# A new order of events, new fillers and a second clearing engine in an eight-core attention and experts kernel

## The chip, the cores and the metric

The program runs on all 8 cores of one Trainium2 chip, one launch, no traffic between the cores. The metric is the device time of the slowest core in microseconds; the median of several executions is compared. A core has TensorE (PE, its weight load is PEld), VectorE (DVE), ScalarE (ACT), GpSimd (POOL) and SyncE (SP, here only for transfers). Each engine runs its own list of instructions in order; semaphores join them.

## The reference, cut to what matters

```python
# x: (4, 512, 128)
def ffn(x):                                # called twice, the same weights
    x = x + mla_attention(rmsnorm(x))      # 16 heads of 8, latent of 64, rope, causal softmax
    return x + moe(rmsnorm(x))             # 4 experts of 512, argmax gate, relu
def attn(x):                               # cosine similarity of all rows
    return softmax(x @ x.T / (norms * norms.T)) @ x + x
x = x + 0.5 * ffn(layernorm(x))
x = x + attn(layernorm(x))
x = x + 0.5 * ffn(layernorm(x))
```

## The kernel before

Two cores share a batch of 512 tokens. The first `ffn` is computed by both for all 512 tokens, in two passes of 256 queries, items 0 and 1; the middle attention for all 512; the last `ffn` only for the core's own 256 tokens, every other one, item 2 (`LAST`). So the causal limit of item 2 differs between the cores of a pair and comes as data.

A pass goes: projections and rope; for each of 4 head groups the scores of the queries (`max` units), whose row maximum DVE takes (L1463), `nmax` (L1476, L1478, the split of the maxima), `T_MAX` (PE turns them, DVE adds them to the queries, L1485), then scores again, keys by queries (`score` units, PE L1230), exponentials on ACT (L799) into `pT`, the keys that a query may not see cleared by POOL (L668 in items 0 and 1; `later_keys`, L688, in item 2), and `SUM` (PE L1056, keys times values). `T_OUT`, `T_O`, `WO`, `T_X2`, `LOGIT`, `FROW`, `CHOSEN` are the short chain to the experts. The experts are 16 chunks of the hidden width: `HIDDEN` (L934 to L936, three products), relu on ACT (L892), `second` (L1248, four products into one sum); `mask` (DVE L1565) prepares an expert's input. `finish` (L1574) adds the residual. Items 0 and 1 share one stretch of code: item 1's attention overlaps item 0's chain, and the two expert loops follow each other. Setup pieces (`first`, `high`: the first expert weights split in two parts on DVE and ACT; `OWN`, `idle`, `gate`, `wq`) are spread over the first attention.

What sets the order is one text, `MERGE`, L193. Each letter takes the next event of one stream (f front, q query, m maxima, t turned maxima, s scores, p sums, c chain, e experts, g placing of queries and keys, and so on), a digit a setup event. `SCHEDULE` is the result, and every engine walks through it and issues what it has to do for each event. So a changed letter moves an event on all engines at once. `score_banks` and `work_banks` hand out the PSUM banks in the same order, 3 pairs for `max` and `score`, 2 or 3 single ones for the rest, so banks move with the order too.

Fillers: `WARM` gives, for an event, a number of products of 128x512 in bf16 (`keep_warm`, PE L1188) whose result is overwritten. They are issued after the wait for the event's bank and before the event's own waits. The loop over `work` events calls `keep_warm` only where the event is not a sum of an odd group and not a second part of an even one:

```python
summed = [sums_of(item, g) for g in range(NG)]
if not any(k in names[g % 2 == 0:] for g, names in enumerate(summed)):
    pe.wait_ge(*w_free[i].at(0, use - 1))
    keep_warm((what, k, item), W[i])
```

So the entries for `SUM10`, `SUM11`, `SUM01`, `SUM21`, `SUM30` and `SUM31` issue nothing.

In item 2 a group has 4 score units: 0 and 1 (two head pairs, 3 key tiles each), 2 and 3 (the same pairs, the last key tile). `later_keys` on POOL clears a unit by a multiplication in int32 with `own_keep`, two instructions for units 0 and 1, one for units 2 and 3. `SUM30` waits for both of units 0 and 1 of group 3, `SUM31` for 2 and 3, through `own_causal`.

## Time and profile before

| | us |
|---|---|
| median of 3 runs | 216.76 (215.28 to 216.87) |
| the profiled execution | 215.21 |
| its span, slowest core (7) | 213.5 |
| outside the span | 1.7 |
| spans of the other cores | 209.4 (core 4), 212.5 to 213.2 |
| PE busy | 181.2 (85%), 1387 products, 153 of them fillers |
| DVE busy | 118.5 (55%) |
| ACT busy | 92.1 (43%) |
| POOL busy | 52.0 (24%) |

The stages of core 7: first projections to 25 us, row maxima of items 0 and 1 to 66, scores of item 1 beside item 0's chain to 92, both expert loops to 125, middle attention and the front of item 2 to 156, attention of item 2 to 186, its chain to 195, its experts to 211. A line of a timeline gives the start, the duration from first to last of the merged instructions, engine, line, operation, written and read tiles, count, and in brackets the idle time before and what ended it. The granted clock is 1.00 at 2.4 GHz and 0.50 at 1.2 GHz.

### The profile page before, as it was taken

What the parts mean: (1) busy time and instruction counts of PE and PEld (TensorE: products, weight loads), DVE (VectorE), ACT (ScalarE), POOL (GpSimd) and SP (SyncE); (2) the same over time, 40 slices, a digit from 0 to 9 for tenths busy, and PEclk for the clock granted to TensorE, in tenths of its full rate; (3) what the DMA queues carried; (4) which work ended last, traced back from release to release, by engine and by line L of the source; (5) the groups of instructions that cost most, each with busy time, mean ns of one, the idle gap of its engine ahead of it and who ended that gap; (6) DMA issues with size and microseconds to landing.
All of it is one profiled execution on the core that took longest, in us unless ns stands there. A gap on an engine that the chain in (4) does not pass through costs nothing. (4 is left out here: it accounts for less than half of the span.)

```text
span 213.5 us, 3879 instructions; the slowest of 8 cores (209.4 to 213.5 us)
## 1 busy us (share of the span) xinstructions
PE 181.2 (85%) x1387; PEld 118.5 (56%) x1387; DVE 118.5 (55%) x467; ACT 92.1 (43%) x173; POOL 52.0 (24%) x126
## 2 busy tenths in 40 slices
PE   2999798478986999899999999877898997677994
PEld 1543465223443445569979966644543645344994
DVE  4449498997877343442544136275779783136110
ACT  3052729300226569556536625221443637412452
POOL 7780001700323215400201021014000546620000
PEclk9999999758999699999999999999999999999799
DMA  2599000000000000000000000000000000000000
GB/s 61 119 185 297 18 0 0 2 0 5 0 0 0 3 0 5 0 3 0 0 3 2 0 3 0 0 0 3 0 0 2 2 3 0 3 0 0 3 0 25
DMA packets 3770, 3.97 MB, mean 19 GB/s; under 512 B 1572, under 2 KB 3240, under 8 KB 3496
## 3 DMA queue, kind: packets, MB, share of 16 engines
q1 hardware_dynamic: 3752, 3.74, 7.2%
q8 instruction: 11, 0.18, 0.3%
...
HBM read 3.60 MB, written 0.13 MB: 17 GB/s over the span
## 5 line engine op out<-in xcount | busy, mean ns | idle before, releaser
L799 ACT ACTIVATE pT<-score 128x768 f32<-128x768 f32 (+2 forms) x40 | 30.4, 814 | 30.9 <-PE score L1230 30.9
L1248 PE MATMUL score<-w,hid 128*128 128x128 f32 x192 | 31.1, 286 | 0.5 <-ACT hid L892 0.2
L1463 DVE CUSTOM_DVE_ANT_0 score<-score,mask_q 128x128 f32<-128x128 f32 (+3 forms) x64 | 29.2, 522 | 3.7 <-PE score L1211 3.6
L1188 PE MATMUL work<-mask_q,ident_b 128*128 128x512 bf16 x99 | 28.6, 426 | 0.4 <-DVE own_rest L1348 0.4
L1248 PEld LDWEIGHTS score<-w,hid 128*128 128x128 f32 x192 | 26.1, 196 | 1.3 <-ACT hid L892 1.3
L892 ACT ACTIVATE hid<-work,b 128x256 f32<-128x256 f32 x38 | 17.9, 474 | 18.8 <-PE work L936 18.8
L668 POOL TENSOR_SCALAR_AFFINE_SELECT pT<-pT 128x256 f32<-128x256 f32 x32 | 13.0, 437 | 34.6 <-ACT pT L799 34.6
L1211 PE MATMUL score<-ks,qs 32*128 32x256 f32 (+3 forms) x96 | 16.6, 433 | 3.5 <-DVE row_max L1463 2.0
L1056 PE MATMUL work<-pT,v 128*32 128x256 f32 (+3 forms) x320 | 17.3, 343 | 2.3 <-POOL pT L668 1.2
L1463 DVE CUSTOM_DVE_ANT_0 score<-score,own_mask 128x512 f32<-128x512 f32 (+1 forms) x32 | 17.0, 588 | 3.9 <-PE score L1211 3.9
L688 POOL TENSOR_TENSOR pT<-pT,own_keep 128x128 int32<-128x128 int32 (+1 forms) x24 | 12.4, 547 | 25.7 <-ACT pT L799 25.7
L1188 PE MATMUL score<-mask_q,ident_b 128*128 128x512 bf16 x54 | 14.6, 385 | 4.3 <-DVE row_max L1463 4.2
L1188 PEld LDWEIGHTS work<-mask_q,ident_b 128*128 128x128 bf16 x99 | 10.1, 109 | 12.0 <-issue 5.0
L934 PE MATMUL work<-xe,w 128*128 128x256 f32 x38 | 14.5, 381 | 0.7 <-DVE xe_low L1565 0.7
L1211 PEld LDWEIGHTS score<-ks,qs 32*128 32x128 f32 x96 | 7.6, 192 | 13.2 <-issue 7.5
L1230 PE MATMUL score<-qs,ks 32*128 32x256 f32 (+3 forms) x160 | 11.7, 314 | 2.4 <-ACT pT L799 1.3
L1463 DVE DVE_READ_ACCUMULATOR2_ANT row_max<- 128x1 f32 x96 | 13.5, 140 | 0.0
L1565 DVE SCALAR_TENSOR_TENSOR xe<-chosen,n2T_high 128x256 fp32r<-128x256 bf16 x12 | 5.1, 425 | 14.9 <-PE work L936 11.4
L1056 PEld LDWEIGHTS work<-pT,v 128*32 128x32 f32 x320 | 8.5, 112 | 8.2 <-issue 1.6
L1230 PEld LDWEIGHTS score<-qs,ks 32*128 32x128 f32 x160 | 7.8, 189 | 7.8 <-issue 6.1
L935 PE MATMUL work<-xe_low,w 128*128 128x256 f32 x38 | 11.0, 289 | 0.0
L936 PE MATMUL work<-xe,w 128*128 128x256 f32 x38 | 10.9, 287 | 0.0
...
## 6 DMA issues: line engine op xcount, KB each, us to landing
...
```

Of the source, the lines that this page charges most:

```text
L668: ins = pool.affine_select(out=tile, in_=tile, compare_op=ALU.is_ge, fill=0.0, base=0, pattern=[[0, tile.shape[1]], [1, P]], channel_multi ...
L688: ins = pool.tensor_tensor(bits, bits, own_keep[:, 0:n, :].rearrange("p n q -> p (n q)").unsqueeze(1).to_broadcast([P, 2, n * STEP]), ALU. ...
L799: nc.scalar.activation(dst, src, ACT.Exp, scale=SCALE).then_inc(sc_free[i].sem, 1)
L892: nc.scalar.activation(hid[:, c % 4, 0:OWN], W[i][:, 0:OWN], ACT.Relu, bias=b1[:, c:c + 1])\
L934: pe.matmul(bank[:, 0:cols], high, x_high, start=True, stop=False)
L935: pe.matmul(bank[:, 0:cols], high, x_low, start=False, stop=False)
L1056: last = pe.matmul(bank[32 * j:32 * j + 32, q0:q0 + seen], v[:, col:col + 32], pT[:, g % 2, j, at:at + seen], start=(kt == 0 and g % 2 == ...
L1188: pe.matmul(bank[:, :], ident_b[:, :], mask_q[:, :], start=True, stop=True)
L1211: last = pe.matmul(SC[i][:, j, to:to + cols], q_rows[:, (first + qt) * P:(first + qt + 1) * P], k_rows[:, 0:cols], start=True, stop=True)
L1230: last = pe.matmul(SC[i][:, j, at:at + seen], k_rows[:, k0:k0 + P], q_rows[:, base + q0:base + OWN], start=True, stop=True)
L1248: last = pe.matmul(accum_y[:, t * P:(t + 1) * P], hid[:, c % 4, t * P:(t + 1) * P], w2[:, c, :], start=False, stop=(c == NCH - 1 and t == ...
L1463: ins = V_.tensor_tensor_reduce(SC[i][:, j, to:to + cols], SC[i][:, j, to:to + cols], masks[:, T - cols:T], 1.0, LOWEST, ALU.add, ALU.max, ...
```

## The change

The order text is new in nearly all of its parts, with the banks that follow from it. `WARM` is new; counted as issued, fillers go from 153 to 138: item 0 from 68 to 65, item 1 from 51 to 37, item 2 from 34 to 36. In group 3 of item 2, units 1 and 3 (the second head pair) are cleared on DVE instead of POOL, by an AND in int32 with `own_all_bits`, which DVE makes at unit 1; a semaphore of its own, `own_causal_v`, tells PE. Some moves that the text below speaks of: `first` of expert 0 ahead of `u`, `PUT_Q2` and `PUT_K2` without fillers; `gate` and `first` of expert 2 between the maxima ahead of `T_MAX2` of item 0; `T_MAX1` of item 1 ahead of `SUM30` of item 0; `T_O` of item 0 after `score9` of item 1 instead of after `score6`; item 1's `CHOSEN` after `HIDDEN14` of item 0; `rnorm` after `mid_norm`; `LATENT` of item 2 ahead of `norm`.

```diff
--- before.py
+++ after.py
@@ -118,6 +118,12 @@
 def keys_seen(item, qt):
 
     return T // TILES * (qt + 1) if item == LAST else P * (FIRST_TILE[item] + qt + 1)
+
+
+def by_vector(item, unit):
+
+    g, u = divmod(unit, PER_GROUP[item])
+    return item == LAST and g == NG - 1 and u % GROUP == 1
 
 
 def causal_part(item, part):
@@ -191,10 +197,10 @@
 
 
 MERGE = """
-ff1f5qff067qffqqs8qfggggmmtgg3mmumtw2sgmtwgmmmmmmmxmtmtmwxpsmmm4tstmtmmptmttwpspspspsstpttmtsstscsps
-spsscpssspcxspcppcpoccxocpeeeeeeeceeeeeeceececeeceeeceececeeceeeeceeoceeoeeeeeeceeaeceeeeeeeeeeaeeec
-eeeeeeeeeaaefrfarfafaafrfaffffffffffqffqfqqqfffsggggmmgmgmumgtmmmtmgsmtustmmtmspmtpmsmsttpspspsppppp
-ccccccccocoeeeeeeeeeeeceeeceeeeeeeeeeeeeeeeeee
+ff17fq5ff860qffqqqsfggggmmtgg3mmwmtu2mtswggmmmmmmmmtmtpsmm4mwmtstmtmmmpstpttpstspssptpxtxmtsxstsspss
+wcsspcpssspcsppcxcpoccoccpepeeeeeeeeeeeeeeccecceeeeeceeceeceeececcecoeeeeeaoeeeeeeeeceeeeeeeeeeceeee
+eeeeeaeeaeaeffarafarfffarafffffffffffqfqfqqqffgfsgggmmmgmgumgtmmtmsmmtustgmmmptsmtpmsmtsptspsppspppp
+cccccccocoeeceeeeceeeeeeeeceeeeeeeeeeeeeeeeeee
 """
 
 
@@ -257,16 +263,16 @@
 
 
 WARM = {
-    ('max', 4, 0): 1, ('score', 3, 0): 2, ('work', 'HIDDEN1', 0): 3, ('work', 'HIDDEN14', 0): 6,
-    ('work', 'LATENT', 0): 1, ('work', 'PUT_K2', 0): 3, ('work', 'PUT_K3', 0): 2, ('work', 'PUT_Q0', 0): 6,
-    ('work', 'PUT_Q2', 0): 5, ('work', 'SUM10', 0): 20, ('work', 'T_MAX1', 0): 8, ('work', 'T_MAX2', 0): 18,
-    ('work', 'T_MAX3', 0): 3, ('work', 'T_Z', 0): 10, ('max', 1, 1): 1, ('max', 13, 1): 3, ('score', 1, 1): 1,
-    ('work', 'HIDDEN10', 1): 1, ('work', 'LATENT', 1): 6, ('work', 'RROW0', 1): 7, ('work', 'RROW1', 1): 7,
-    ('work', 'SUM11', 1): 37, ('work', 'SUM21', 1): 1, ('work', 'T_MAX3', 1): 7, ('work', 'T_OUT1', 1): 4,
-    ('work', 'T_OWN', 1): 8, ('work', 'V', 1): 6, ('max', 12, 2): 4, ('max', 3, 2): 3, ('max', 5, 2): 2,
-    ('max', 7, 2): 5, ('max', 8, 2): 4, ('score', 6, 2): 1, ('score', 7, 2): 3, ('work', 'CHOSEN', 2): 6,
-    ('work', 'LOGIT', 2): 2, ('work', 'SUM21', 2): 4, ('work', 'SUM30', 2): 12, ('work', 'SUM31', 2): 3,
-    ('work', 'T_O', 2): 1, ('work', 'T_OUT0', 2): 1, ('work', 'WO', 2): 2}
+    ('max', 1, 0): 1, ('max', 6, 0): 7, ('score', 1, 0): 3, ('score', 3, 0): 2, ('work', 'OWN', 0): 4,
+    ('work', 'PUT_Q0', 0): 10, ('work', 'PUT_Q3', 0): 4, ('work', 'SUM10', 0): 25, ('work', 'T_MAX1', 0): 6,
+    ('work', 'T_MAX2', 0): 18, ('work', 'T_MAX3', 0): 1, ('work', 'T_Z', 0): 9, ('max', 13, 1): 3,
+    ('max', 14, 1): 1, ('max', 2, 1): 1, ('score', 15, 1): 1, ('work', 'HIDDEN15', 1): 1,
+    ('work', 'LATENT', 1): 3, ('work', 'PUT_K0', 1): 4, ('work', 'RROW0', 1): 3, ('work', 'SUM31', 1): 13,
+    ('work', 'T_MAX3', 1): 5, ('work', 'T_OWN', 1): 10, ('work', 'T_U1', 1): 5, ('max', 12, 2): 1,
+    ('max', 2, 2): 2, ('max', 3, 2): 3, ('max', 5, 2): 5, ('max', 7, 2): 7, ('score', 10, 2): 1,
+    ('score', 6, 2): 1, ('score', 7, 2): 3, ('score', 8, 2): 1, ('work', 'CHOSEN', 2): 6,
+    ('work', 'LOGIT', 2): 3, ('work', 'SUM01', 2): 5, ('work', 'SUM11', 2): 39, ('work', 'SUM21', 2): 15,
+    ('work', 'SUM30', 2): 11, ('work', 'SUM31', 2): 12, ('work', 'T_O', 2): 3}
 
 
 WORK_AT = work_banks()
@@ -336,6 +342,7 @@
         own_mask = sb("own_mask", [P, T], BF16)
         own_seen = sb("own_seen", [P, STEP], BF16)
         own_keep = sb("own_keep", [P, 2, STEP], I32)
+        own_all_bits = sb("own_all_bits", [P, 2, STEP], I32)
         mid_u = sb("mid_u", [P, NT, D + 1])
         n = sb("n", [P, NT, D])
         stats = sb("stats", [P, NT, 6])
@@ -445,6 +452,7 @@
         dve_step = signal("dve_step")
         causal = signal("causal", NG * GROUP)
         own_causal = sem("own_causal")
+        own_causal_v = sem("own_causal_v")
         own_keep_ready = sem("own_keep_ready")
 
         n_made, mid_u_made = [[signal(f"{name}_by_{engine}", NT // 2) for engine in ("dve", "act")] for name in ("n", "mid_u")]
@@ -706,7 +714,8 @@
                 elif what == "score" and causal_part(item, k % PER_GROUP[item] // GROUP):
                     future_keys(item, k)
                 elif what == "score" and item == LAST:
-                    later_keys(k)
+                    if not by_vector(item, k):
+                        later_keys(k)
                 elif what == "mid_moments":
                     pool.wait_ge(*mid_pow_in.at(0, k + 1))
                     pool.tensor_tensor(mid_out[:, k, :, :].rearrange("p k t -> p (k t)"), mid_in[:, k, :, :].rearrange("p k t -> p (k t)"),
@@ -1125,7 +1134,10 @@
                     g, part = int(name[3]), int(name[4])
                     first = PER_GROUP[item] * g + GROUP * part
                     if item == LAST:
-                        pe.wait_ge(own_causal, first + GROUP)
+                        units = range(first + GROUP)
+                        pe.wait_ge(own_causal, len([unit for unit in units if not by_vector(item, unit)]))
+                        if g == NG - 1:
+                            pe.wait_ge(own_causal_v, part + 1)
                     elif not causal_part(item, part):
                         for i, k in last_of(item, "score", range(first, first + GROUP)):
                             pe.wait_ge(*sc_free[i].at(0, k))
@@ -1477,6 +1489,20 @@
                                       high_bits[:, 0:1].unsqueeze(2).to_broadcast([P, tiles, heads]), ALU.bitwise_and))
                 V_.tensor_tensor(rest, whole, leading, ALU.subtract).then_inc(max_ready.sem, 1)
 
+            def later_keys(unit):
+
+                g, u = divmod(unit, PER_GROUP[LAST])
+                i, k = scores(LAST, "score", unit)
+                pair = GROUP_UNITS[LAST][u][0][0]
+                if u < GROUP:
+                    then(V_.tensor_scalar(own_all_bits[:, :, :], own_seen[:, :].unsqueeze(1).to_broadcast([P, 2, STEP]), 0.0, -1.0, ALU.is_ge, ALU.mult))
+                dve.wait_ge(*sc_free[i].at(0, k))
+                for at, n in OWN_DIAGONALS[u // GROUP]:
+                    bits = pT[:, g % 2, 2 * pair:2 * pair + 2, at:at + n * STEP].bitcast(I32)
+                    ins = V_.tensor_tensor(bits, bits, own_all_bits[:, 0:n, :].rearrange("p n q -> p (n q)").unsqueeze(1).to_broadcast([P, 2, n * STEP]),
+                                           ALU.bitwise_and)
+                ins.then_inc(own_causal_v, 1)
+
             def shift_queries(item, g):
 
                 i, first = bank_of(item, f"T_MAX{g}"), FIRST_TILE[item] * P
@@ -1672,6 +1698,9 @@
                     maxima(item, k)
                 elif what == "nmax":
                     split_max(item, k)
+                elif what == "score":
+                    if by_vector(item, k):
+                        later_keys(k)
                 elif what == "mask":
                     mask(item, k)
                 elif what == "finish":
```

## Rows read from the trace of the kernel before

**Rows 1.** The head of the page
```profile
span 213.5 us, 3879 instructions; the slowest of 8 cores (209.4 to 213.5 us)
```

**Rows 2.** Busy us in stretches: PE, PEld, DVE, ACT, POOL, each (count); then the granted clock
```profile
66.00:92.00 26.00, 22.66 (x266) 12.75 (x267) 11.12 (x44) 17.80 (x27) 9.49 (x22) 0.93 0.01 2
...
92.00:125.00 33.00, 32.82 (x262) 30.36 (x260) 12.14 (x49) 17.15 (x38) 2.43 (x3) 1.00 0.00 1
...
195.00:213.00 18.00, 15.36 (x112) 14.80 (x112) 2.57 (x7) 7.49 (x16) 0.00 (x0) 0.91 0.03 8
```

**Rows 3.** Timeline of DVE (start, duration), the last experts, core 7, then core 4
```profile
193.67 0.43 DVE L1553 TENSOR_TENSOR n2T_low<-n2T,n2T_high 128x256 f32<-128x256 f32 x1
...
210.79 0.42 DVE L1574 SCALAR_TENSOR_TENSOR res<-score,own_rows 128x256 f32<-128x256 f32 x1 [7.04 <-PE score L1248]
...
191.16 0.43 DVE L1553 TENSOR_TENSOR n2T_low<-n2T,n2T_high 128x256 f32<-128x256 f32 x1
...
206.71 0.42 DVE L1574 SCALAR_TENSOR_TENSOR res<-score,own_rows 128x256 f32<-128x256 f32 x1 [7.04 <-PE score L1248]
```

**Rows 4.** Timeline of DVE, both ends of the stretch around 71 us, cores 4, 4, 7
```profile
58.33 0.42 DVE L1485 TENSOR_TENSOR qs<-qs,work 128x256 fp32r<-128x256 f32 x1 [1.26 <-PE work L961]
...
88.29 0.43 DVE L1553 TENSOR_TENSOR n2T_low<-n2T,n2T_high 128x256 f32<-128x256 f32 x1
...
90.77 0.43 DVE L1553 TENSOR_TENSOR n2T_low<-n2T,n2T_high 128x256 f32<-128x256 f32 x1
```

**Rows 5.** Timeline of DVE in the first row maxima, core 7 from here on
```profile
50.15 0.42 DVE L1485 TENSOR_TENSOR qs<-qs,work 128x256 fp32r<-128x256 f32 x1 [1.37 <-PE work L961]
...
59.45 0.42 DVE L1485 TENSOR_TENSOR qs<-qs,work 128x256 fp32r<-128x256 f32 x1 [1.25 <-PE work L961]
```

**Rows 6.** Timelines of PE, ACT and DVE, item 0's way to its experts
```profile
78.00 0.44 PE L911 MATMUL work<-ident,o 128*128 128x128 f32 x2
...
86.43 0.44 ACT L742 ACTIVATE x2T<-work 128x256 f32<-128x256 f32 x1
...
91.98 0.42 DVE L1565 SCALAR_TENSOR_TENSOR xe<-chosen,n2T_high 128x256 fp32r<-128x256 bf16 x1 [0.78 <-ACT chosen L742]
```

**Rows 7.** Timeline of PE, fillers within the two expert loops
```profile
93.31 0.82 PE L1188 MATMUL score<-mask_q,ident_b 128*128 128x512 bf16 x3
...
106.65 1.46 PE L1188 MATMUL work<-mask_q,ident_b 128*128 128x512 bf16 x6
```

**Rows 8.** Timelines of DVE, ACT, PE, DVE, POOL, middle attention and front of item 2
```profile
127.76 0.56 DVE L1602 TENSOR_TENSOR root<-mid_in,mid_out 128x2 f32<-128x2 f32 x1 [1.19 <-POOL mid_out L712]
...
128.69 0.15 DVE L1591 SCALAR_TENSOR_TENSOR shift_mid<-mv,mid_out 128x2 f32<-128x2 f32 x1
...
140.71 0.60 ACT L742 ACTIVATE xT<-work 128x512 f32<-128x512 f32 x1 [3.52 <-PE work L920]
...
141.80 1.00 PE L952 MATMUL work<-wdkv_centered,xT 128*128 128x64 f32 x8
...
143.29 0.62 DVE L1357 BATCH_NORM_STATS2 lat_stats<-work 128x6 f32<-128x64 f32 x4
...
144.73 1.01 POOL L653 TENSOR_TENSOR factor_lat<-powin_lat,half_pow 128x4 f32<-128x4 f32 x1 [2.18 <-DVE powin_lat L1411]
```

**Rows 9.** Chain that ended last, in order of time, item 2's attention
```profile
177.99 0.19 DVE max_parts L1478
...
181.21 1.03 ACT pT L799
...
182.31 2.25 POOL pT L688 x4
```

**Rows 10.** Timelines of PE, DVE and POOL, item 2's attention
```profile
184.61 1.29 PE L1056 MATMUL work<-pT,v 128*32 128x256 f32 x32 [0.67 <-POOL pT L688]
...
168.32 0.66 DVE L1478 TENSOR_TENSOR max_parts<-row_max,max_parts 128x8 f32<-128x8 f32 x1
...
167.11 2.25 POOL L688 TENSOR_TENSOR pT<-pT,own_keep 128x256 int32<-128x256 int32 x4 [19.86 <-ACT pT L799]
```

## The prediction

> **What bounds the kernel now.** I read the head of the page for the spread of the cores: 209.4 to 213.5 us, on the same instructions [rows 1]. Then the busy times by stretch. In the two expert loops, 92 to 125 us, PE is busy for 32.82 of 33 us, fillers included: whatever PE no longer issues there comes off the time. From 66 to 92 us no engine is full, PE 22.66 of 26, ACT 17.80: there the order of the waits sets the time. The clock is 0.93 from 66 to 92, 1.00 in the loops and 0.91 in the last experts [rows 2].
>
> Then core 4 beside core 7, for what a fall of the clock costs. From the end of the split of the experts' input to the last sum, core 7 takes 210.79 - 193.67 = 17.12 us and core 4, with no fall, 206.71 - 191.16 = 15.55. One fall in work bound by PE costs 1.57 us [rows 3]. Around 71 us core 7 fell too: 90.77 - 59.45 = 31.32 against 88.29 - 58.33 = 29.96 us, 1.36 us [rows 4, 5]. In the 18 us with a clock of 0.91 the time at 1.2 GHz is 0.09 x 18 / 0.5 = 3.2 us, so half clock costs about 1.57 / 3.2 = 0.49 us for each us of it, where PE is the bound.
>
> Last the timelines of each engine, stage by stage, for the idle time before an instruction and its releaser. That is where a new order can gain.
>
> **The change, part by part.** I walked both orders through the engines from the durations of the rows, and looked for what each moved event waits for.
>
> *First maxima, 25 to 66 us.* DVE has no pause but for short ones; the two that stand out are its waits for `T_MAX1` (1.37 us) and `T_MAX2` (1.25 us) of item 0, PE being held by 8 and 18 fillers ahead of them [rows 5]. After the change `T_MAX1` has 6, and DVE reaches both waits later, since `gate` and `first` of expert 2 now lie among the maxima before `T_MAX2`. Both pauses should close: 2.6 us at best. Against it: `u` of item 0 now comes to ACT after `T_MAX0`, and behind it in ACT's queue stand two exponentials, `first` of expert 1, and the copies of `PUT_Q3` and `PUT_K3`. DVE waits for that `first`, and PE for the placed keys before `max6`. I count 0.6 us for each of these two new waits. The end of this stage gains between 2.6 and -1.2 us. I take 0.5, nearer to the middle, since the 18 fillers stay.
>
> *Item 0's chain beside item 1's scores, 66 to 92 us.* The chain turns `o` at 78.00, copies `x2T` at 86.43 behind exponentials on ACT, and DVE starts on the first mask at 91.98 after waiting 0.78 us for `CHOSEN` [rows 6]. Moving `T_MAX1` of item 1 ahead of `SUM30` lets it be turned about 2 us sooner, and the later groups follow. But `high` of experts 0 and 1 and `first` of expert 3 (three ACT pieces of 512 columns; the nearest row is the copy of `xT`, 0.60 us [rows 8]) now lie among the exponentials, and `T_O` is behind `score9`. The bounds: PE's idle time of 26 - 22.66 = 3.3 us above, and below a loss of 1.8 us if all three ACT pieces lie on the path. By my walk the first mask is ready 1.0 us earlier than by the shift of the stage before, at equal clock. I take 1.0.
>
> *Expert loops.* Within the loops the fillers of `HIDDEN1` (3), `HIDDEN14` (6) and, for item 1, `HIDDEN10` (1) go, and one comes (`HIDDEN15`). Three take 0.82 us from first to last and six 1.46, so one takes 0.64 / 3 = 0.213 us [rows 7]. Nine fewer are 1.9 us. They had no wait to cover: `HIDDEN14` had its mask and its bank. With `CHOSEN` one chunk later, both masks of item 1 are still done before `HIDDEN0` of item 1. `mask1` now stands ahead of `finish` on DVE, two instructions of 0.42 us [rows 6] behind `HIDDEN15`; the relu of `HIDDEN15` and eight products of `second` cover them, and if not, up to 0.4 us are lost. I take 1.9, at least 1.5.
>
> *Middle attention.* POOL's power lets DVE go on at 127.76, but `shift_mid` starts at 128.69, behind four instructions of `rnorm`; with the order turned, `T_U1` and its copy come 0.93 us sooner. Behind them, `RROW1`'s copy now stands after `esim0` on ACT, which takes part of it back. Between 0 and 0.93, I take 0.6. *Front of item 2.* `xT` is there at 140.71 + 0.60 = 141.31, but `LATENT` starts at 141.80 after 6 fillers; with 3 it starts 0.45 us earlier. It ends at 142.80, and its statistics start at 143.29 because `norm` is ahead on DVE; in the new order they do not wait. The power on POOL then starts 0.9 us before 144.73 [rows 8], and `norm` fits under it. `T_OWN` (10 fillers instead of 8) still ends before the `zn` tiles. Between 0.45 and 0.95, I take 0.9.
>
> *Item 2's maxima and scores, 156 to 181 us.* `T_MAX0` ahead of `max7`, `T_MAX1` and the scores sooner, against `PUT_K3` behind `ROWS` and a pause before `max8`. My walk ends 0.85 us earlier at `score12`; each wait in it is one of some 0.5 us, so a loss of 0.5 is possible as well. I take 0.5.
>
> *The clearing on DVE.* The exponential of unit 12 ends at 182.24, POOL then clears units 12 and 13 in 2.25 us, 1.13 each [rows 9], and PE, idle for 0.67 us, starts `SUM30` at 184.61 [rows 10]. After: POOL has unit 12 done at 182.31 + 1.13 = 183.44. DVE takes unit 13 when its exponential ends, at most 1.03 us after that of unit 12, by 183.27, in two instructions. The nearest row is L1553, two inputs of 256 columns in 0.43 us [rows 3]; half of the columns is at most that. So at most 0.86 us, ending by 184.13, and `SUM30` gains 0.5 to 0.67. It cannot gain more, since PE is busy until 184.61 - 0.67. Behind the waiting DVE stand the first half of the division and unit 15; the division is not needed before the second half, 4 us later, and `SUM31` is issued a us after `SUM30`. `own_all_bits` is one instruction, done while DVE would wait for unit 13's exponential. But a small DVE instruction, L1478, took 0.66 us at 168.32, inside POOL's clearing, [rows 10] against 0.19 us at 177.99 [rows 9]. If each of the two were held by 0.45 us, little would be left, 0.1 us. POOL has only unit 14 to do meanwhile, so I take 0.6, lower end 0.1.
>
> The Trainium skill (SBUF — State Buffer, on the two sides of SBUF) says that DVE with two SBUF inputs and a reading GpSimd instruction exclude each other, the later one waiting for the whole of the other. The trace agrees with the 0.66 us; by the rule the gain here would be at the lower end, 0.1 to 0.3 us.
>
> Sum: 0.5 + 1.0 + 1.9 + 0.6 + 0.9 + 0.5 + 0.6 = 6.0 us. The profiled execution took 215.21 us, 213.5 of span and 1.7 around it; it becomes 209.2. The median shown is 1.55 us above it, so I forecast 216.76 - 6.0 = 210.8 us, with the falls of the clock as they are now.
>
> **The rivals.**
> *More falls of the clock.* The stretch from 125 to 156 us has 34 fillers, 34 x 0.213 = 7.2 us of PE; 25 are left, and the two before `WO` in item 2 are gone. It has not fallen there on core 7. Two more falls at 1.4 to 1.6 us give 213.8. The Trainium skill (TensorE: Matmul & The Clock Gate, on oscillation) warns that waits of PE bring the clock down and that the next work starts slow; core 4 against core 7 shows the price, not the cause.
> *No fall.* If the new places spare the slowest core both falls (1.36 and 1.57), 207.8. Core 4 shows that it can be.
> *The new waits eat it.* First maxima lose 1.2, item 0's chain 1.8, nothing is gained in middle attention and item 2's scores; 1.9 + 0.9 + 0.6 stay: 216.76 - 0.4 = 216.4.
> *Slower.* PE falls to 1.2 GHz inside the expert loops, because the ten fillers there are gone, and stays. At 0.49 us per us it takes 6.0 / 0.49 = 12 us of it to be back at the old time, and 17 of the 33 us for 1% more, 219. Against it: PE is busy there without them.
>
> **How the numbers follow.** Forecast 0.48; more falls 0.20; no fall 0.12; waits 0.13; slower 0.07. About 1% is what a measurement can tell: 214.6 and 218.9 are the limits. Faster: 0.48 + 0.12 + three quarters of the 0.20 = 0.75; within: 0.05 + 0.13, less a hundredth for the waits going further, 0.17; slower 0.08. The range leaves out the last two cases, 0.20: from 207.0 (no fall, with a bit more than the sum) to 215.5 (more falls, and first maxima lost).
>
> **What would show it.** 137 or 138 fillers in place of 153; the first mask near 90 us and the second loops' end near 121.5 to 122 (125.0 now); pauses before L1485 in the first maxima gone; POOL's power for `zn` 5 us or so earlier; the chain of waits through DVE or POOL clearing with no 2.25 us of L688. A first mask at 92 or later, new idle time of DVE before `first` or before `max6`, or more stretches at 0.5 would make the forecast wrong.

## The result and the profile after

| | before | after |
|---|---|---|
| median | 216.76 us | 214.41 us |
| ratio to before, 95% interval | | 0.9912 [0.9891, 0.9932] |
| profiled execution, its longest span | 215.21, 213.5 us | 213.88, 212.1 us |

The changed kernel is faster by 2.35 us, medians of 23 executions each. The forecast was 6.0 us. The list of cores of the kernel after (span and mean granted clock) shows two groups, near 208 and from 211 us:

```profile
core 0: 208.7 us, clock 0.974
core 1: 208.0 us, clock 0.975
core 2: 208.7 us, clock 0.974
core 3: 208.3 us, clock 0.973
core 4: 208.2 us, clock 0.984
core 5: 211.2 us, clock 0.952
core 6: 212.1 us, clock 0.952
core 7: 211.1 us, clock 0.957
```

The three late cores of this execution lie on one die; in the other executions cores of either die have the same clocks, 0.951 to 0.957, and the same spans.

The metric is that of the slowest core, so the question has two halves: what the order gave on a core whose clock hardly fell, and what the falls took. For the first half, core 4 of both kernels, which between the first maximum and the last sum had one fall near 40 us and no other. The two falls are not of one length, as the granted clock (third number from the end) of core 4 shows, before and after:

```profile
36.00:54.00 18.00, 11.94 (x69) 4.95 (x68) 17.13 (x68) 4.42 (x7) 5.63 (x12) 0.72 0.01 2
...
36.00:54.00 18.00, 13.69 (x83) 6.17 (x82) 15.95 (x61) 4.29 (x9) 4.32 (x10) 0.81 0.01 2
```

That is (1 - 0.72) x 18 / 0.5 = 10.1 us at 1.2 GHz before and (1 - 0.81) x 18 / 0.5 = 6.8 us after; in finer stretches the first is 10.2. The timeline of DVE, core 4 before (start, duration), at item 0's first maximum, the end of the loops, the first sum of the middle attention, the shift of item 2's latents, and its first maximum:

```profile
25.14 0.30 DVE L1463 CUSTOM_DVE_ANT_0 score<-score,mask_q 128x128 f32<-128x128 f32 x1 [3.01 <-PE score L1211]
...
122.52 0.42 DVE L1574 SCALAR_TENSOR_TENSOR x_rows<-score,x_rows 128x256 f32<-128x256 f32 x1 [6.72 <-PE score L1248]
...
135.49 0.17 DVE L1624 RECIPROCAL recip_m<-score 128x2 f32<-128x2 f32 x1 [1.56 <-PE score L1043]
...
143.26 0.25 DVE L1370 SCALAR_TENSOR_TENSOR shift_lat<-lat_mv,factor_lat 128x4 f32<-128x4 f32 x1 [1.18 <-POOL factor_lat L653]
153.37 0.70 DVE L1463 CUSTOM_DVE_ANT_0 score<-score,own_mask 128x512 f32<-128x512 f32 x1 [2.22 <-PE score L1211]
```

The same timeline, core 4 after, with the shift by `T_MAX2`, the two split inputs of the experts and the last sum beside them:

```profile
26.46 0.30 DVE L1475 CUSTOM_DVE_ANT_0 score<-score,mask_q 128x128 f32<-128x128 f32 x1 [3.00 <-PE score L1223]
...
60.31 0.42 DVE L1511 TENSOR_TENSOR qs<-qs,work 128x256 fp32r<-128x256 f32 x1
...
89.69 0.42 DVE L1579 TENSOR_TENSOR n2T_low<-n2T,n2T_high 128x256 f32<-128x256 f32 x1
...
122.60 0.42 DVE L1600 SCALAR_TENSOR_TENSOR x_rows<-score,x_rows 128x256 f32<-128x256 f32 x1 [6.27 <-PE score L1260]
135.63 0.17 DVE L1650 RECIPROCAL recip_m<-score 128x2 f32<-128x2 f32 x1 [1.56 <-PE score L1052]
...
142.62 0.25 DVE L1382 SCALAR_TENSOR_TENSOR shift_lat<-lat_mv,factor_lat 128x4 f32<-128x4 f32 x1 [0.47 <-POOL factor_lat L661]
152.75 0.70 DVE L1475 CUSTOM_DVE_ANT_0 score<-score,own_mask 128x512 f32<-128x512 f32 x1 [2.19 <-PE score L1223]
...
189.97 0.43 DVE L1579 TENSOR_TENSOR n2T_low<-n2T,n2T_high 128x256 f32<-128x256 f32 x1
205.52 0.42 DVE L1600 SCALAR_TENSOR_TENSOR res<-score,own_rows 128x256 f32<-128x256 f32 x1 [7.05 <-PE score L1260]
```

With the marks of before in [rows 3, 4], the differences between neighbours are the stages. The start of the first maximum is left out as a common shift: over the eight cores it lies between 25.1 and 26.5 us in both kernels, 25.7 on the mean.

| stage, core 4 | before | after | change | predicted |
|---|---|---|---|---|
| first maximum to the queries shifted by `T_MAX2` | 33.19 | 33.85 | +0.7 | -0.5 |
| to item 0's split input of the experts | 29.96 | 29.38 | -0.6 | -1.0 |
| both expert loops | 34.23 | 32.91 | -1.3 | -1.9 |
| to the first sum of the middle attention | 12.97 | 13.03 | +0.1 | -0.6 |
| to the shift of item 2's latents | 7.77 | 6.99 | -0.8 | -0.9 |
| to item 2's first maximum | 10.11 | 10.13 | 0.0 | 0 |
| item 2's attention to the split input | 37.79 | 37.22 | -0.6 | -1.1 |
| last experts | 15.55 | 15.55 | 0.0 | 0 |
| sum | 181.57 | 179.06 | -2.5 | -6.0 |

The 2.5 us are more than the order gave. Part of them is the shorter fall: in the changed kernel the queries go from the shift by `T_MAX1` to that by `T_MAX2` in 8.6 to 8.8 us on the five cores with a fall of 6.8 us, and in 9.1 us on core 5 with one of 10.2. And the cores differ in the first row: before, it lies between 33.2 and 34.1 us, and core 4 is the fastest of the eight; after, between 33.4 and 33.9 on cores 0 to 4, and 34.2 on core 5. Over all timed executions the cores with one fall take 209.7 us before and 207.8 after, so about 2 us is the better figure, and with falls of one length it would be a few tenths less.

For the second half, core 6, the slowest one. Busy times and granted clock (third number from the end) in four stretches of it:

```profile
54.00:66.00 12.00, 10.45 (x48) 4.48 (x49) 9.54 (x35) 3.02 (x5) 2.98 (x8) 0.86 0.00 0
134.00:146.00 12.00, 9.79 (x52) 6.36 (x52) 7.22 (x36) 2.19 (x4) 3.55 (x4) 0.86 0.00 0
160.00:172.00 12.00, 10.30 (x99) 6.18 (x98) 9.98 (x40) 5.10 (x10) 3.14 (x6) 1.00 0.01 3
192.00:204.00 12.00, 10.48 (x74) 10.01 (x74) 3.67 (x10) 5.18 (x12) 0.00 (x0) 0.86 0.00 0
```

A clock of 0.86 over 12 us is 0.14 x 12 / 0.5 = 3.4 us at 1.2 GHz. So core 6 fell at 55, 140 and 195 us beside 10.2 us at 41, 20.4 us in all. Core 7 of before had 10.2 us, 3.4 us at 71 and 3.4 us at 196, 17.0 in all. From the first maximum to the last sum core 6 takes 183.8 us, 4.8 more than core 4; before, core 7 took 185.2, 3.6 more than its core 4. On the stages of core 4 there are 2.5 us, and the falls took 1.2 of them back on the slowest core of this execution. On the mean of the eight cores there is not more half speed, 14.9 us before and 13.2 after up to the last sum. Gone are the falls at 71 us, new are those at 55 and at 163 us, and cores 5 and 6 now have 20.4 us each, where the most of before was 17.0. In the expert loops the clock stayed at 1.00, where the rival "slower" wanted its falls.

Now the waits, first part. Timelines of ACT, DVE, POOL and PE, core 6, after, and in a second fence the same two splits on DVE, core 4 before:

```profile
34.51 1.65 ACT L762 ACTIVATE u<-x_rows,shift_in,factor_in 128x128 f32<-128x128 f32 x4 [5.74 <-DVE shift_in L1382]
36.07 1.49 ACT L808 ACTIVATE pT<-score 128x768 f32<-128x768 f32 x2
37.45 0.71 ACT L817 ACTIVATE hid<-hid,n2w 128x512 f32<-128x512 f32 x1
...
38.20 1.86 DVE L1351 TENSOR_SCALAR esim<-hid,high_bits 128x512 int32<-128x512 int32 x1 [0.98 <-ACT hid L817]
...
57.22 0.49 DVE L1351 TENSOR_SCALAR esim<-hid,high_bits 128x512 int32<-128x512 int32 x1
...
61.51 0.42 DVE L1511 TENSOR_TENSOR qs<-qs,work 128x256 fp32r<-128x256 f32 x1 [1.76 <-PE work L970]
...
38.64 1.68 POOL L676 TENSOR_SCALAR_AFFINE_SELECT pT<-pT 128x256 f32<-128x256 f32 x4
...
55.70 5.56 PE L1200 MATMUL work<-mask_q,ident_b 128*128 128x512 bf16 x17
```

```profile
33.69 0.49 DVE L1339 TENSOR_SCALAR esim<-hid,high_bits 128x512 int32<-128x512 int32 x1 [0.78 <-ACT hid L808]
...
37.55 0.63 DVE L1339 TENSOR_SCALAR esim<-hid,high_bits 128x512 int32<-128x512 int32 x1
```

DVE waits 0.98 us for `first` of expert 1, but before it waited 0.78 us for `first` of expert 0, so the wait is 0.2 us longer and not new. Its next instruction then takes 1.86 us beside POOL's work, where the same takes 0.49 alone and took 0.63 before. PE's wait for the placed keys, the other one that was feared, makes no pause on DVE. The `T_MAX1` pause is 0.52 us; it was 1.37 on core 7 [rows 5], but 0.72 on core 4. That of `T_MAX2` is gone on core 4. On core 6 it is 1.76, because the fall at 55 lies on the 18 fillers: 5.56 us for 17 of them, 4.06 on core 0.

Loops and middle. In the second half of item 0's experts, PE of core 0, after, and then the middle attention on DVE of core 6 in a fence of its own:

```profile
98.93 0.68 PE L961 MATMUL work<-wo,oT 128*128 128x128 f32 x4 [0.71 <-ACT oT L751]
```

```profile
126.49 0.63 DVE L1617 SCALAR_TENSOR_TENSOR shift_mid<-mv,mid_out 128x2 f32<-128x2 f32 x1 [1.12 <-POOL mid_out L721]
...
130.62 0.87 DVE L1642 SCALAR_TENSOR_TENSOR esim<-rrow,norm_in,work 128x256 f32<-128x256 f32 x2 [1.34 <-ACT rrow L862]
...
134.55 0.75 DVE L1642 SCALAR_TENSOR_TENSOR esim<-rrow,norm_in,work 128x512 f32<-128x512 f32 x1 [2.40 <-PE work L998]
...
136.85 0.17 DVE L1650 RECIPROCAL recip_m<-score 128x2 f32<-128x2 f32 x1 [1.56 <-PE score L1052]
```

The output projection of item 1 stands in PE's queue right behind its transposes and waits 0.71 us for their copy: a new wait inside the loops. In the middle, `shift_mid` starts as soon as POOL's power is there, as forecast ([rows 8] had 0.93 us between), but two later waits, for the copy of `RROW1` and for PE, take all of it.

The clearing, timelines of ACT, POOL, DVE and PE, core 6:

```profile
180.04 2.51 ACT L808 ACTIVATE pT<-score 128x1024 f32<-128x1024 f32 x4 [0.25 <-PE score L1242]
...
178.13 4.78 POOL L696 TENSOR_TENSOR pT<-pT,own_keep 128x256 int32<-128x256 int32 x9 [1.24 <-ACT pT L808]
...
182.08 0.97 DVE L1502 TENSOR_TENSOR pT<-pT,own_all_bits 128x256 int32<-128x256 int32 x2 [3.15 <-ACT pT L808]
...
183.20 1.29 PE L1065 MATMUL work<-pT,v 128*32 128x256 f32 x32 [0.99 <-DVE pT L1502]
```

And all instructions of the DVE clearing, with the shortest, median and longest time in ns:

```profile
L1502 DVE TENSOR_TENSOR pT<-pT,own_all_bits x3: 282/509/537, 182.1 to 183.5; 128x128 int32<-128x128 int32 x2, 128x256 int32<-128x256 int32 x1
```

From unit 12's exponential to `SUM30` it takes 183.20 - 180.04 = 3.16 us; before it took 184.61 - 181.21 = 3.40 [rows 9, 10]. The gain is 0.24 us and not 0.6: DVE's two instructions take 0.97 us beside POOL's clearing, and PE idles for 0.99 us before the sum. One of the two has 128 columns, as has the third, which runs at 183.5 us, when POOL is done. The third takes 0.28 us; of the two, neither takes less than 0.51.

### The profile page after: what moved, and what is told of

Its sections match the earlier page's. It is cut to its first block, busy times and chain, and to the rows that moved or that the text cites. A ratio compares the mean times of both kernels' runs of the same rounds, so it can differ in the third digit from the quotient of the medians.

```text
span 212.1 us, 3848 instructions; the slowest of 8 cores (208.0 to 212.1 us)
## 1 busy us (share of the span) xinstructions
PE 177.9 (84%) x1360; PEld 117.4 (55%) x1372; DVE 121.0 (57%) x471; ACT 92.0 (43%) x173; POOL 49.5 (23%) x123
## 4 chain that ended last, share of the span: by engine, by line
PE 43%; DVE 29%; issue 12%; ACT 11%; DMA 2%; POOL 1%; SPq 0%; DVEq 0%; ACTq 0%; POOLq 0%
DVE score L1475 11%; PE score L1260 8%; ACT pT L808 6%; PE work L1200 6%; PE work L1065 4%; PE score L1223 2%; PE work L961 2%; PE score L1242 2%; PE score L1200 2%; PE work L943 2%; DVE row_max L1475 2%; DMA wdkv<-in_WdkvT 2%; PE work L945 2%; PE work L944 2%; PE work L929 1%
## 5 line engine op out<-in xcount | busy, mean ns | idle before, releaser
L808 ACT ACTIVATE pT<-score 128x768 f32<-128x768 f32 (+2 forms) x40 | 30.1, 814 | 31.2 <-PE score L1242 31.1
L1200 PE MATMUL work<-mask_q,ident_b 128*128 128x512 bf16 x77 | 24.0, 454 | 0.5 <-issue 0.4
L1223 PE MATMUL score<-ks,qs 32*128 32x256 f32 (+3 forms) x96 | 17.1, 440 | 6.6 <-DVE row_max L1475 4.1
L676 POOL TENSOR_SCALAR_AFFINE_SELECT pT<-pT 128x256 f32<-128x256 f32 x32 | 12.3, 418 | 36.7 <-ACT pT L808 36.7
L1065 PE MATMUL work<-pT,v 128*32 128x256 f32 (+3 forms) x320 | 17.1, 336 | 1.2 <-DVE pT L1502 1.0
L696 POOL TENSOR_TENSOR pT<-pT,own_keep 128x128 int32<-128x128 int32 (+1 forms) x21 | 11.0, 553 | 26.1 <-ACT pT L808 26.1
L1200 PEld LDWEIGHTS work<-mask_q,ident_b 128*128 128x128 bf16 x83 | 9.2, 116 | 11.5 <-issue 7.0
L1200 PE MATMUL score<-mask_q,ident_b 128*128 128x512 bf16 x49 | 13.7, 386 | 1.9 <-DVE row_max L1475 1.3
L1475 DVE DVE_READ_ACCUMULATOR2_ANT row_max<- 128x1 f32 x96 | 13.6, 142 | 0.0
L1242 PE MATMUL score<-qs,ks 32*128 32x256 f32 (+3 forms) x160 | 10.9, 306 | 1.9 <-ACT pT L808 1.0
L1242 PEld LDWEIGHTS score<-qs,ks 32*128 32x128 f32 x160 | 7.3, 183 | 5.9 <-issue 4.2
```

Of the source, the lines that this page charges most:

```text
L676: ins = pool.affine_select(out=tile, in_=tile, compare_op=ALU.is_ge, fill=0.0, base=0, pattern=[[0, tile.shape[1]], [1, P]], channel_multi ...
L808: nc.scalar.activation(dst, src, ACT.Exp, scale=SCALE).then_inc(sc_free[i].sem, 1)
L1065: last = pe.matmul(bank[32 * j:32 * j + 32, q0:q0 + seen], v[:, col:col + 32], pT[:, g % 2, j, at:at + seen], start=(kt == 0 and g % 2 == ...
L1200: pe.matmul(bank[:, :], ident_b[:, :], mask_q[:, :], start=True, stop=True)
L1223: last = pe.matmul(SC[i][:, j, to:to + cols], q_rows[:, (first + qt) * P:(first + qt + 1) * P], k_rows[:, 0:cols], start=True, stop=True)
L1242: last = pe.matmul(SC[i][:, j, at:at + seen], k_rows[:, k0:k0 + P], q_rows[:, base + q0:base + OWN], start=True, stop=True)
```

## The experiments

My theory: the order gives what the stages show, its missing parts are three (DVE beside POOL in the first part, the projection's wait in the loops, DVE beside POOL in the clearing), and how far the median follows is set by where the clock falls, which the fillers decide. The rivals: the missing part is in the order as a whole; or the falls come and go with no relation to the fillers. Before stood at 216.0 to 216.7 us beside these runs. "A core with one fall" is one of clock 0.974 or 0.975, whose only fall is the one of 10.2 us near 40 us; its time is the mean over all the timed runs, 209.7 us for the kernel before. In the changed kernel, e1 and e3 the corresponding core has a clock of 0.984 and a fall of 6.8 us; in the changed kernel it takes 207.8 us. A base kernel is named with each experiment: some start from an earlier one.

**Clearing on POOL (e1).** The changed kernel with only the clearing undone.

```diff
-    return item == LAST and g == NG - 1 and u % GROUP == 1
+    return False
-                        if g == NG - 1:
-                            pe.wait_ge(own_causal_v, part + 1)
```

> The changed kernel, with all four units of item 2's last group cleared on POOL again; order and fillers as changed. Theory (DVE and POOL hold each other up, so that DVE's two instructions took 0.97 us instead of 0.62 and SUM30 came only about 0.2 us sooner): the time from unit 12's exponential to SUM30 goes from 3.16 to 3.4 us, the kernel is 0.2 to 0.3 us slower than the changed one. Rival (the move is worth what I forecast): 0.6 us slower. Rival (it costs): the same or faster.

Measured 216.26 us, ratio 0.9997 [0.9959, 1.0035]. Cores of clock 0.984 take 207.8 us, as in the changed kernel. From unit 12's exponential to `SUM30` it takes 3.41 us against 3.16, and from item 2's first maximum to its split input 37.4 us against 37.2. The edit is worth 0.2 us on an undisturbed core. Yet the median is 1.9 us higher: on cores 1, 5 and 6 the clock now fell for 10.2 us at 183 us, where nothing falls in the trace of the changed kernel. Cores 1 and 5 take 211.9 and 211.6 us; with the longer falls of core 6, at 41 and 137 us, ahead of it, a clock of 0.936 that no timed execution of the changed kernel has, 214.4 us on the mean. A change of 0.2 us in the order moved the median by nearly ten times that, and the undisturbed cores show that the rest came through the clock.

**First part as before (e2).** The changed kernel with the first 50 letters of the order text and the fillers of this stretch from the kernel before, all else as changed; 128 fillers. The cut shows what differs.

```diff
-ff17fq5ff860qffqqqsfggggmmtgg3mmwmtu2mtswggmmmmmmm
+ff1f5qff067qffqqs8qfggggmmtgg3mmumtw2sgmtwgmmmmmmm
-    ('max', 1, 0): 1, ('max', 6, 0): 7, ('score', 1, 0): 3,
-    ('work', 'OWN', 0): 4, ('work', 'PUT_Q0', 0): 10,
-    ('work', 'PUT_Q3', 0): 4, ('work', 'T_Z', 0): 9, ('max', 2, 1): 1
+    ('max', 4, 0): 1, ('work', 'LATENT', 0): 1, ('work', 'PUT_K2', 0): 3,
+    ('work', 'PUT_K3', 0): 2, ('work', 'PUT_Q0', 0): 6,
+    ('work', 'PUT_Q2', 0): 5, ('work', 'T_Z', 0): 10, ('max', 1, 1): 1
```

> The changed kernel, but its first 50 order letters (up to max4 of item 1) and the fillers of those events are those of before. Theory (u of item 0 behind T_MAX0 makes ACT late for first of expert 1; DVE waits 0.98 us and then its split instruction is held up by POOL, 1.86 us instead of 0.6, so the first part lost about 1 us): T_MAX1's shift comes 0.9 to 1.3 us earlier after the first maximum than in the changed kernel (24.8 us there on an undisturbed core), and the undisturbed cores end 0.7 to 1.2 us earlier. Rival (the loss is made up behind it, since T_MAX2 comes only 0.2 us late): ends within 0.3 us of the changed kernel. Rival (clock): with fewer fillers more cores fall more often, and the slowest core is as slow as before or slower in spite of it.

Measured 213.16 us, ratio 0.9862 [0.9825, 0.9899], and 23.7 us from the first maximum to the queries shifted by `T_MAX1`, 24.8 to 25.1 in the changed kernel, most cores at 25.0. The new first part costs 1.1 to 1.4 us, where I had booked a gain of 0.5. The trace names the price: the two splits take 0.49 and 0.63 us again, not 0.47 and 1.86, and the wait is 0.78 and not 0.98, 1.4 us together. A core with one fall takes 205.7 us, 4.0 under the 209.7 of before, both with a fall of 10.2 us, and 2.1 under the 207.8 of the changed kernel, more than the 0.7 to 1.2 expected. As the third rival had it, more cores fall more often, half of them four times now; the slowest is still earlier, at 211.4 us.

**`RROW1` ahead of the first similarity (e3).** Two letters of the changed kernel are exchanged.

```diff
-eeeeeaeeaeaeffarafarfffarafffffffffffqfqfqqqffgfsgggmmmgmgumgtmmtmsmmtustgmmmptsmtpmsmtsptspsppspppp
+eeeeeaeeaeaeffarafrafffarafffffffffffqfqfqqqffgfsgggmmmgmgumgtmmtmsmmtustgmmmptsmtpmsmtsptspsppspppp
```

> The changed kernel with two events exchanged in the middle attention: RROW1 ahead of esim0, so that ACT copies RROW1 before the exponentials of esim0. Theory (this order took back what rnorm behind mid_norm had given): the second similarity starts about 0.7 us sooner after finish (6.1 instead of 6.8 us), recip_m comes 12.3 to 12.5 us after finish instead of 13.0, the kernel gains 0.5 to 0.7 us. Rival (DOTS1 has DOTS0's bank, so PE waits for the first similarity anyway and the third one on PE sets the end): less than 0.2 us.

Measured 213.9 us, ratio 0.9874 [0.9815, 0.9932], and 12.9 us from the end of the loops to the first sum, 13.0 before the edit. The wait of 1.34 us for `RROW1` was not on the path: with the row there in time, DVE waits 1.22 us for PE at the same place, and the third similarity's wait for PE stays at 2.32 us (2.40). The rival won. The 0.5 us between the medians is within their intervals.

**The old fillers in the new order (e4).** The changed kernel with 153 fillers at the places of before.

```diff
 WARM = {
-    ('max', 1, 0): 1, ('max', 6, 0): 7, ('score', 1, 0): 3, ('score', 3, 0): 2, ('work', 'OWN', 0): 4,
+    ('max', 4, 0): 1, ('score', 3, 0): 2, ('work', 'HIDDEN1', 0): 3, ('work', 'HIDDEN14', 0): 6,
...
```

> The changed kernel's order and clearing with the fillers of before, entry by entry (153 issued instead of 138). Theory (nine fillers less in the expert loops are worth 0.213 us each, 1.9 us, and three less before LATENT 0.45 us, but half the cores fall once more with the new set): both expert loops together take 1.5 to 2 us longer than in the changed kernel, LATENT 0.45 us later; undisturbed cores 2 to 2.5 us slower. Rival (the fillers in the loops stood mostly in waits): 1.0 us or less in the loops. On the clock: if the new filler set causes the additional falls at 55, 137 and 195 us, they are rarer here and the slowest core is no slower than in the changed kernel (212.5 us); if the new order does, they stay and it is above 214 us.

Measured 217.59 us, ratio 1.0067 [1.0039, 1.0096]. From the first `HIDDEN` to the last sum the loops take 33.6 us instead of 31.1, and a core with one fall 211.4. With the fillers of before, the new order is slower than the old one, also on cores with no further fall. The falls of this run are neither those of before nor those of the changed kernel: none at 195 us, three at 55 and 140, and one core with 6.8 us each at 68 and 160. Order and fillers together place them.

**The old fillers without ten (e8).** The kernel before, without the ten fillers in its loops.

```diff
-('work', 'HIDDEN1', 0): 3, ('work', 'HIDDEN14', 0): 6, ('work', 'HIDDEN10', 1): 1
```

> The kernel before, only the ten fillers inside the two expert loops left out (HIDDEN1 3, HIDDEN14 6, HIDDEN10 of item 1 1). Theory (fillers in a stretch that PE bounds cost their own time): from the first HIDDEN to finish of item 1 29.8 to 30.2 us instead of 32.1; the kernel is 2 us faster (214.4, ratio 0.990), as much as the whole change. Rival (they kept the clock up): a fall inside or behind the loops appears that before did not have there, and 1 us or less is left. Rival (they stood in waits): under 0.7 us.

Measured 213.88 us, ratio 0.9891 [0.9845, 0.9936]. The loops take 30.5 us, 32.1 before: 1.6 us for ten, 0.16 each, where [rows 7] had 0.213. In the new order nine more cost 2.5 us (e4), 0.28 each. In the median this single edit gives as much as the whole change.

**The order of before in the loops (e7).** The kernel e2 with the order of before from the item 0 chain to the middle, and no fillers in the loops; the four ahead of item 1's `T_OUT1` come back with it.

```diff
-wcsspcpssspcsppcxcpoccoccpepeeeeeeeeeeeeeeccecceeeeeceeceeceeececcecoeeeeeaoeeeeeeeeceeeeeeeeeeceeee
-eeeeeaeeaeaeffarafarfffarafffffffffffqfqfqqqffgfsgggmmmgmgumgtmmtmsmmtustgmmmptsmtpmsmtsptspsppspppp
+wcsspcpssspcspcppcpoccxocpeeeeeeeceeeeeeceececeeeceeececeeceeeeceeoceeoeeeeeeceeaeceeeeeeeeeeaeeec
+eeeeeeeeeaaeffarafarfffarafffffffffffqfqfqqqffgfsgggmmmgmgumgtmmtmsmmtustgmmmptsmtpmsmtsptspsppspppp
```

> e2_first_part_old with the order of before from SUM20 of item 1 to finish of item 1 (both expert loops), the fillers of HIDDEN1, HIDDEN14 and HIDDEN10 left out, so both loops have no filler inside. Theory (the new order costs something in the loops: WO of item 1 directly behind T_O waits 0.71 us for ACT, and T_OUT1 and T_U0 lie inside; that hid half of what nine fillers less bring): from the first HIDDEN to finish of item 1 it takes 29.8 to 30.3 us instead of 31.1, the kernel gains about 1 us, if the first HIDDEN is not later. Rival (the loops are bound by weight loads in either order): 30.9 to 31.2 us.

Measured 213.36 us, ratio 0.9865 [0.9824, 0.9907]. The loops take 30.5 instead of 31.1 us, but the first `HIDDEN` starts 1.0 us later after the first maximum. What the new order loses in the loops it had won ahead of them.

**Eight fillers for eighteen (e6).** The kernel e2 with ten fewer ahead of `T_MAX2`.

```diff
-('work', 'T_MAX2', 0): 18
+('work', 'T_MAX2', 0): 8
```

> e2_first_part_old with 8 fillers before T_MAX2 of item 0 instead of 18. Theory (where the clock falls at 54 us the 18 fillers take 5.6 us instead of 4.0 and hold T_MAX2 up by 2 us, which DVE waits for): on cores with that fall T_MAX2's shift comes about 2 us earlier (32.4 us after the first maximum instead of 34.5), the slowest cores gain up to 2 us. On cores without it nothing changes, since DVE hides the fillers there. Rival (the 18 fillers hold the clock up after 58 us): other falls between 58 and 75 us take the gain back, 1.4 us each.

Stretches of that run, two of core 5 and then one of core 3:

```profile
54.00:66.00 12.00, 9.36 (x58) 4.34 (x57) 9.52 (x33) 2.33 (x4) 1.48 (x4) 0.73 0.00 0
...
160.00:172.00 12.00, 10.90 (x65) 6.85 (x66) 9.30 (x40) 5.45 (x11) 2.25 (x4) 0.86 0.00 1
```

```profile
54.00:76.00 22.00, 20.17 (x135) 9.27 (x135) 14.09 (x53) 8.63 (x13) 5.10 (x15) 0.61 0.00 1
```

`T_MAX2` is reached up to 1.8 us sooner on the cores that fell at 54 us (32.7 and 33.2 us after the first maximum, 34.5 in e2) and no sooner on the others (31.9 to 32.5, 32.1 to 32.6 in e2), and the kernel is slower: 217.21 us, ratio 1.0044 [1.0018, 1.007]. On seven cores the clock fell for 6.8 to 17.1 us from 58 to 61 us on, and on all of them again between 126 and 148; on core 3 the 22 us have (1 - 0.61) x 22 / 0.5 = 17 us at 1.2 GHz. The rival won: the ten fillers that went had paid for themselves.

**Fillers at the tail (e5).** The kernel e2 with eleven fillers between item 2's output and its first expert.

```diff
+('work', 'T_OUT1', 2): 3, ('work', 'WO', 2): 2, ('work', 'T_X2', 2): 3, ('work', 'HIDDEN0', 2): 3
```

> e2_first_part_old with 11 more fillers in waits near the end: 3 before T_OUT1, 2 before WO, 3 before T_X2, 3 before HIDDEN0 of item 2. Theory (waits of PE in that chain are what is ahead of the fall at 194 us, which costs 1.6 us in the last experts on the cores that have it, and the fillers lie in waits for ACT and DVE): fewer or no cores fall at 194, the slowest cores end 1.3 to 1.6 us earlier (209.5 to 210 instead of 211.2), no core is later. Rival (the fall follows from where the earlier falls lie): the fall stays on the cores that fell at 54 and 140, no gain. Rival (fillers delay the chain): all cores 0.3 us or more later.

Measured 211.27 us, ratio 0.977 [0.9727, 0.9813]. No core falls at 194 us any more, and a core with one fall takes 205.9, 0.2 over e2. Eleven more matmuls that compute nothing took 1.9 us off the median, as expected.

**The projection later (e11).** Item 1's `WO` behind the second maxima of unit 7 and `HIDDEN9`, on the kernel e5.

```diff
-wcsspcpssspcsppcxcpoccoccpepeeeeeeeeeeeeeeccecceeeeeceeceeceeececcecoeeeeeaoeeeeeeeeceeeeeeeeeeceeee
+wcsspcpssspcsppcxcpoccoccpepeeeeeeeeeeeeeecceceeceeeceeceeceeececcecoeeeeeaoeeeeeeeeceeeeeeeeeeceeee
```

> The kernel e5 with item 1's output projection put behind the second maxima of unit 7 and the matmul HIDDEN9, instead of right behind its transposes, in the expert loops; nothing is left out. Theory: the 0.71 us that TensorE waits for ScalarE's copy of oT there stands on the path, so the loops from the first HIDDEN to the last second maxima take 30.4 to 30.6 instead of 31.1 us, and the kernel is 0.5 to 0.7 us faster than e5: 210.6 to 210.8. Rival: the wait is only put elsewhere, as VectorE's order sets the loops; under 0.2 us: 211.1 to 211.4.

PE's timeline, core 0 of this run:

```profile
96.81 0.68 PE L961 MATMUL work<-wo,oT 128*128 128x128 f32 x4
```

The wait is gone, the loops take 30.2 us, a core with one fall takes 205.6 us instead of 205.9, and the kernel 210.9 us, ratio 0.9759 [0.971, 0.9807]. The loops are 0.8 us shorter, so the 0.71 us was on their path. In the median only 0.4 us shows, which the intervals do not tell from nothing.

**Fillers in the middle (e9).** The kernel e5 with six more in the middle: `T_U1` eight instead of five, `T_X` three.

```diff
-('work', 'T_U1', 1): 5
+('work', 'T_U1', 1): 8, ('work', 'T_X', 1): 3
```

> The kernel e5 with six more fillers in the middle: T_U1.1 has eight instead of five, T_X.1 has three instead of none; nothing of the computation is left out. The clock theory: the falls that the traces of e2 and e5 show between 135 and 142 us (3.4 us each) come after the gap of TensorE in the residual of the last attention, and fillers in it take them away; the cores that had one end 1.0 to 1.5 us earlier and the slowest of eight about 1 us: about 210.3 (209.5 to 211.3). Rival one, the falls only move to another place: 211.3, same clocks. Rival two, the fillers lie in front of needed matmuls and cost 0.3 to 0.5 us each place: 211.6 to 212.0.

Measured 211.9 us, ratio 0.9815 [0.979, 0.984]. No core falls between 127 and 142 us now, where five of eight did with the tail's fillers alone. Six cores ran at 0.975 and took 206.2 us; the other two fell at 55 and at 164 us, took 210.2 and set the time. The fillers did what was expected where they stand, but the median is not the 210.3 expected: another pair of falls decided.

**Eight of the eighteen moved ahead (e10).** The kernel e5 again.

```diff
-('work', 'T_MAX2', 0): 18
+('work', 'T_MAX2', 0): 10, ('max', 9, 1): 4, ('max', 10, 1): 4
```

> The kernel e5 with eight of the eighteen fillers ahead of the transpose T_MAX2 moved to the first maxima (max9.1 four, max10.1 four), so T_MAX2 keeps ten; the count is the same. The clock theory: the 1.8 us that T_MAX2 stands behind its fillers goes, and if the fall at 54 to 55 us comes from the thin stretch before them it goes too: the first part 1.0 to 1.8 us shorter, the kernel 209.5 to 210.5. Rival: the stretch in front of T_MAX2 needs its eighteen as in e6, and falls of 7 us or more stand at 59 to 61 us: 214 to 217.

Measured 211.1 us, ratio 0.9739 [0.9679, 0.9799]. Nothing falls at 54 us on any core, nor at 60, so the rival is out: it is not the eighteen in one place that hold the clock. The first part is not shorter as I had expected: 33.1 us on an undisturbed core from the first maximum to the shift by `T_MAX2`, against 32.1 to 32.6. Such a core takes 206.7 us instead of 205.9, and the falls at 136 and 163 stay.

**All together (e12).** The kernel e5 with the middle's fillers, the moved eight, the later projection, and `score8` of item 2 with three fillers instead of one; 147 fillers, not the 145 of the expectation.

```diff
-('work', 'T_MAX2', 0): 18, ('work', 'T_U1', 1): 5, ('score', 8, 2): 1
+('work', 'T_MAX2', 0): 10, ('max', 9, 1): 4, ('max', 10, 1): 4,
+('work', 'T_U1', 1): 8, ('work', 'T_X', 1): 3, ('score', 8, 2): 3
```

> The kernel e5 with the edits of e9, e10 and e11 together, and score8.2 with three fillers instead of one: 145 fillers in all; nothing of the computation is left out. By the clock theory the falls at 54 us (e10 had none on any core) and at 133 to 137 us (e9 had none on any core) stay away, and the loops keep the 0.8 us of e11; against that the six more fillers in the middle cost 0.3 us and the eight moved ones 0.7 us on a core without those falls. So a core with the fall at 41 us alone is at 206.2 (205.6 + 0.3 + 0.7, less what two places share), and one that falls at 164 us as well at 207.8; the slowest of eight about 208, the kernel 209.7 (209.0 to 210.6). Rival one: the fall at 161 to 164 us, which e9 shows on its two cores with a fall at 54, becomes one of 6.8 us on most cores once the earlier ones are gone: 210.5 to 211.5. Rival two: each new filler only moves a fall and costs its own time, so the kernel is not faster than e11: 210.9 or more.

Its cores and, below them, the stretches of its slowest core:

```profile
core 0: 205.8 us, clock 0.975
...
core 4: 207.0 us, clock 0.967
...
core 6: 207.2 us, clock 0.967
```

```profile
54.00:66.00 12.00, 10.30 (x73) 4.68 (x75) 10.87 (x39) 3.25 (x6) 2.92 (x8) 1.00 0.00 0
134.00:146.00 12.00, 10.67 (x59) 5.77 (x58) 8.40 (x40) 2.76 (x6) 3.55 (x4) 1.00 0.00 0
160.00:172.00 12.00, 9.84 (x105) 6.07 (x107) 9.59 (x38) 5.71 (x8) 5.38 (x10) 1.00 0.01 2
192.00:204.00 12.00, 11.92 (x102) 11.73 (x102) 1.52 (x4) 6.65 (x14) 0.00 (x0) 1.00 0.01 1
```

Measured 208.75 us, ratio 0.9649 [0.9621, 0.9676], under the expected 209.7 (209.0 to 210.6). It beats both kernels: it is 7.3 us under the 216.0 of before beside it, and 5.7 under the changed kernel's 214.41. The cores of before kept their clocks of 0.944 to 0.974 beside it, so the even clocks are the kernel's. All cores lie between 205.8 and 207.2 us, and none falls between 54 and 205 us. Its cores of clock 0.975 take 206.0 us, no less than the 205.9 of e5; nearly all of the step from 211.27 is the slowest core coming up to the others. Every core of every kernel here also has a fall of 7 to 14 us that starts between 37 and 44 us. No run removes it. What its length costs can be read between the shifts by `T_MAX1` and `T_MAX2`: 0.3 to 0.5 us from 6.8 to 10.2 us in the changed kernel (above), and here 10.1 to 10.2 us on the two cores with 13.7 us against 9.0 to 9.6 on the others, 0.5 to 1.2 more.

## Why the prediction was wrong

The direction was right and the size was not: 2.35 us came, less than half of 6.0. About 4 of the 6.0 us were not in the order, and the slowest core had more falls than before. By its own steps:

- **First maxima, 0.5.** This term failed: nothing was won. On core 4 0.7 us was lost; the other cores took 33.5 to 34.1 us before and, where the clock did not fall at 55 us, 33.4 to 34.2 after. Undoing this part alone gives 1.1 to 1.4 back. Two new waits were named, at 0.6 each. The one for `first` is 0.2 us longer than before, the one for the placed keys makes no pause; what cost 1.2 us was DVE's split of `first`, which grew from 0.63 to 1.86 us beside POOL and which no term held. The 2.6 us of pauses were read on core 7; on core 4 the one for `T_MAX1` was 0.72 and not 1.37 us. The choice "nearer to the middle" had a stretch of -1.2 to 2.6 and the truth lay in its lower part.
- **Item 0's chain, 1.0.** Right in mechanism, 0.6 measured.
- **Expert loops, 1.9.** 1.3 came. Ten fewer gave 1.6 in the old order and nine fewer 2.5 in the new one, so the price of 0.213 lies between the two. The missing part went to the projection's wait of 0.71 us, from an order change inside the loops that the prediction never looked at; putting it later gave 0.8 back, 2.2 in all.
- **Middle attention, 0.6.** Nothing came. The gain at `shift_mid` was real but ended at PE, three instructions on, whose third pair of similarities sets the end. I had stopped the walk at the first copy.
- **Front of item 2, 0.9.** Right: 0.8. The pause before the statistics and the fillers ahead of `LATENT` were on the path.
- **Item 2's maxima and scores 0.5, clearing 0.6.** 0.6 together. The clearing was 0.24, above the low bound of 0.1 that was kept: the two DVE instructions took 0.97 us, against at most 0.86 booked, because an AND of 128 columns takes at least 0.51 us beside POOL and 0.28 alone. Here the low end was the better guide. The Trainium skill (SBUF — State Buffer, on the two sides of SBUF) has a DVE instruction with two SBUF inputs and a GpSimd one that reads SBUF shut each other out, and by it the prediction had 0.1 to 0.3 us here. The trace agrees with that. DVE's 1.86 us beside POOL in the first part points the same way, though that instruction reads one tile, and no run here shows which of POOL's held it.
- **"With the falls of the clock as they are now."** The assumption that failed for the median. The slowest core had 20.4 us at 1.2 GHz instead of 17.0. The rival "more falls" named the right mechanism, for the stretch from 125 to 156 us, where core 6 fell at 140 and core 5 at 136. But falls in that stretch were not new: before, cores 0, 2 and 6 had them, and only core 7 was read. What was new on the slowest core was the fall at 55 us. That its time, 213.8, comes near the median is luck: it adds two falls to a gain of 6.0 that was not there. The price of 1.57 us for a fall in the last experts held: 209.42 - 192.32 = 17.10 us on core 6 against 15.55 on core 4. Elsewhere the same 3.4 us cost from 1.1 us (core 6 at 140) and 1.2 (at 163) to 1.8 and 2.4 (cores 6 and 7 at 55, on the 18 fillers, against core 5), and 3.4 us more of the fall at 41 cost 0.5 us at most: core 6 lost 4.8 us to 13.6 more us at half clock, 0.35 per us and not 0.49.
- The rival "slower" is out, as the loops stayed at full clock. "The new waits eat it" took the first part and the middle rightly and the chain not.
